# Loading the first expert and normalising four token tiles before the end of the context attention

**Trace summary.** One profiled execution on the slowest core, in us unless ns is written; L12 is line 12 of the kernel. 1 busy time (PEld: TensorE's weight loads), 2 busy tenths in 40 slices (PEclk: granted clock), 3 DMA queues, 4 the chain that ended last, 5 costly groups with the idle time before them and its releaser, 6 DMA issues. The chain is left out here.

```text
span 2405.4 us, 37678 instructions
## 1 busy us (share of the span) xinstructions
PE 2271.8 (94%) x13320; PEld 1902.3 (79%) x13320; DVE 1446.7 (60%) x3266; ACT 1206.1 (50%) x2858; POOL 1169.3 (49%) x1535
## 2 busy tenths in 40 slices
PE   6999999999999999989999999799988889999977
PEld 4888888888888888868888888578867877888856
DVE  5666666666666666666666666632246446666644
ACT  4566666656666666565454444310025336556531
POOL 6666566655666555565344442222056235455432
PEclk9999999999999999999999999899988889999988
DMA  3111111111111001111111110111051011000000
GB/s 107 36 38 38 38 38 38 38 38 38 38 38 34 18 27 47 35 47 62 45 44 44 51 36 0 54 50 39 0 148 45 23 47 31 14 17 14 1 31 36
DMA packets 88590, 94.05 MB, mean 39 GB/s; under 512 B 17776, under 2 KB 65008, under 8 KB 88432
## 3 DMA queue, kind: packets, MB, share of 16 engines
q1 hardware_dynamic: 88432, 91.99, 12.1%
HBM read 85.68 MB, written 6.29 MB: 38 GB/s over the span
## 5 line engine op out<-in xcount | busy, mean ns | idle before, releaser
L540 POOL TENSOR_TENSOR self_probs<-self_probs,self_rsum 128x256 f32<-128x256 f32 x256 | 169.5, 662 | 334.2 <-DVE self_rsum L721 334.2
L192 PE MATMUL quad<-weights_split,hT_hi 128*128 128x512 f32 x768 | 318.9, 415 | 7.1 <-DVE weights_split L815 7.1
L194 PE MATMUL quad<-weights_split,hT_hi 128*128 128x512 f32 x768 | 303.4, 395 | 0.0
L193 PE MATMUL quad<-weights_split,hT_lo 128*128 128x512 f32 x768 | 301.9, 393 | 0.0
L2134 POOL TENSOR_SCALAR latent_probs<-latent_probs,latent_rsum 128x320 f32<-128x320 f32 x128 | 137.6, 1087 | 168.0 <-DVE latent_rsum L2192 168.0
L192 PEld LDWEIGHTS quad<-weights_split,hT_hi 128*128 128x128 f32 x768 | 145.1, 189 | 37.3 <-issue 10.2
L194 PEld LDWEIGHTS quad<-weights_split,hT_hi 128*128 128x128 f32 x768 | 144.7, 188 | 32.8
L706 DVE TENSOR_REDUCE self_top<-quad 128x1 f32<-128x256 f32 x256 | 107.6, 420 | 96.2 <-PE quad L194 92.4
L983 ACT ACTIVATE self_probs<-quad,self_nmax,self_rms_q 128x256 f32<-128x256 f32 x256 | 145.3, 568 | 38.6 <-DVE self_nmax L714 38.5
L193 PEld LDWEIGHTS quad<-weights_split,hT_lo 128*128 128x128 f32 x768 | 145.6, 190 | 20.1
L992 ACT CAST self_probsT_hi<-turns 128x256 fp32r<-128x256 f32 x256 | 95.0, 372 | 96.3 <-PE turns L1196 96.2
(11 more groups left out here) (357 smaller groups left out, 7155.3 us busy)
## 6 DMA issues: line engine op xcount, KB each, us to landing
weights_raw<-in_L_attn_Wq_dram SPq DMA_DIRECT2D x16, 512.0 KB, 3.9
weights_raw<-in_L_attn_Wk_dram SPq DMA_DIRECT2D x16, 512.0 KB, 5.0
weights_raw<-in_L_attn_Wv_dram SPq DMA_DIRECT2D x16, 512.0 KB, 5.9
weights_raw<-in_L_attn_Wo_dram SPq DMA_DIRECT2D x16, 512.0 KB, 6.7
weights_raw<-in_L_xattn_q_dram SPq DMA_DIRECT2D x8, 1024.0 KB, 5.4
context_raw_o<-in_L_xattn_o_dram SPq DMA_DIRECT2D x8, 1024.0 KB, 5.0
experts_raw<-in_L_experts_dram SPq DMA_DIRECT2D x8, 1024.0 KB, 5.1
latent_raw<-in_L_xattn_q_dram SPq DMA_DIRECT2D x4, 768.0 KB, 4.6
```

The lines of the kernel that those rows point to most:

```text
L192: pe.matmul(out, a_hi, b_lo, start=start, stop=False)
L193: pe.matmul(out, a_lo, b_hi, start=False, stop=False)
L194: return pe.matmul(out, a_hi, b_hi, start=False, stop=stop)
L540: pool.tensor_tensor(row, row, rsum[:, u % 4:u % 4 + 1].broadcast_to([P, SEQ]), ALU.mult)\
```

**Old kernel.**

| what | value |
|---|---|
| time, median of 3 (lowest to highest) | 2403.72 us (2396.92 to 2405.94) |
| the profiled execution: its own time, span of its profile | 2407.96 us, 2405.4 us |
| PE busy | 2271.8 us (94%) |
| DVE busy | 1446.7 us (60%) |
| ACT busy | 1206.1 us (50%) |
| POOL busy | 1169.3 us (49%) |
| mean granted TensorE clock | 0.97 |
| PE busy in 1500 to 1520, 1520 to 1540, 1540 to 1560, 1560 to 1580 us | 19.90, 13.65, 11.76, 17.93 us of 20 |
| granted clock in these | 1.00, 0.91, 0.59, 0.99 |

**Reference program.**

```python
x = x + L0_attn(layernorm(x), ...)
x = x + L0_xattn(layernorm(x), ctx, mask, Wq, Wk, Wv, Wo, gq, gk)   # 32 query heads, 8 kv heads of 128, 64 context rows per sequence
x = x + L0_ffn(layernorm(x), gate_w, expert_w)                      # 8 experts of 512 x 512, the best 2 mixed
x = x + L1_attn(...)
x = x + L1_xattn(...)
x = x + L1_ffn(...)

def L0_ffn(x, gate_w, expert_w):
    logits = einsum('bsh,he->bse', x, gate_w)
    topv, topi = top_k(logits, 2)
    w = softmax(topv)
    w_e = einsum('bske,bsk->bse', one_hot(topi, 8), w)
    return einsum('bsh,eho,bse->bso', x, expert_w, w_e)
```

**Change tried.** The first two experts' weights are loaded by the context attention into buffers that the query weights no longer need (`ContextWeights` gets the views, the semaphores and the helpers). In steps (7, 1) and (7, 2) ACT and POOL split the first expert in four pieces. DVE takes the statistics of tile 0 at the end of step (7, 2) and those of tiles 1, 2 and 3 at the end of step (7, 3); POOL makes their scales; in the closing steps ACT normalises them, PE turns tiles 0 and 1 ahead of the weighing of (8, 0) and tiles 2 and 3 ahead of that of (8, 1), and the hi and lo parts are made by ACT and DVE, the lo parts ahead of `add_out`. The experts' block then normalises tiles 4 to 7 alone, and PE goes through expert tile i and the turn of tile i + 4 by turns. It has no split of the first expert left.

```diff
 class ContextWeights:
+        self.raw_experts = take(self.raw, 0, 8, "p (r k n) -> p r k n", r=2, k=KC)
+        self.experts = [Parts(self.wq.hi[:, i], self.wq.lo[:, i]) for i in range(2)]
...
+    def load_expert(self, sp, io, e, par):
+        sp.dma_start(self.raw_experts[:, par, :, :],
+                     io["L0_experts"][ds(e, 1)].rearrange("a (k p) n -> p (a k) n", p=P))\
+            .then_inc(self.expert_loaded[par], 16)
+
+    def high_expert(self, act, k):
+        if k == 0:
+            act.wait_ge(self.expert_loaded[0], 16)
+        act.copy(self.experts[0].hi[:, k, :], self.raw_experts[:, 0, k, :]).then_inc(self.expert_hi_ready, 1)
+
+    def lower_expert(self, pool, k):
+        pool.wait_ge(self.expert_hi_ready, k + 1)
+        pool.tensor_tensor(self.experts[0].lo[:, k, :], self.raw_experts[:, 0, k, :],
+                           self.experts[0].hi[:, k, :].bitcast(F32), ALU.subtract).then_inc(self.expert_ready, 1)
...
 def context_attention(nc, core, ahead, io, name, eps):
+    NEXT_SUMS = {(GROUPS - 1, 2): (0,), (GROUPS - 1, 3): (1, 2, 3)}
...
+        core.next_norm = following = Norm(core, hT)
+        following.banks, following.h_in = core.proj, tok[:, 0:2, :]
...
 (sync, after the loop of loads)
+                sp.wait_ge(wkv_ready, GROUPS * 2)
+                sp.wait_ge(wq_ready, GROUPS * PIECES)
+                for e in range(2):
+                    ahead.load_expert(sp, io, e, e)
...
 (gpsimd, in step)
+                    if static(k) and k == GROUPS - 1 and p in (1, 2):
+                        for piece in range(2 * p - 2, 2 * p):
+                            ahead.lower_expert(pool, piece)
...
                 rest(pool, step)
+                for i in range(TC // 2):
+                    following.scale(pool, i)
...
 (vector, in step)
                     if attend:
                         shift(*before(k, p, 1))
+                    if static(k) and k == GROUPS:
+                        for i in range(2 * p, 2 * p + 2):
+                            following.lo(dve, i)
                     if output:
                         add_out(*before(k, p, 2))
+                    if static(k) and (k, p) in NEXT_SUMS:
+                        for i in NEXT_SUMS[k, p]:
+                            dve.wait_ge(out_free, step_of(k, p) * 2 - 2)
+                            following.statistics(dve, i)
...
 (scalar, in step)
                     if attend:
                         turn_out(*before(k, p, 1))
+                    if static(k) and k == GROUPS and p == 0:
+                        following.normalise(act, 0)
...
                     if output:
                         probs_hi(*before(k, p, 2))
+                    if static(k) and k == GROUPS and p == 0:
+                        following.normalise(act, 1)
                     if project:
                         split_next(k, p, par)
+                    if static(k) and k == GROUPS - 1 and p in (1, 2):
+                        for piece in range(2 * p - 2, 2 * p):
+                            ahead.high_expert(act, piece)
                     if attend:
                         exponentials(*before(k, p, 1))
+                    if static(k) and k == GROUPS:
+                        for i in range(2 * p, 2 * p + 2):
+                            following.hi(act, i)
+                            if p == 0:
+                                following.normalise(act, i + 2)
...
 (tensor, in step)
                         scores(k2, p2, par if p else 1 - par)
+                    if static(k) and k == GROUPS:
+                        for i in range(2 * p, 2 * p + 2):
+                            if i < RING:
+                                pe.wait_ge(item_free, item_use(GROUPS - 1, PAIRS - 1, i)[0] + 1)
+                            following.turn(pe, i)
                     if output:
                         weigh(*before(k, p, 2))
...
-def expert_mixture(nc, core, io, name):
+def expert_mixture(nc, core, ahead, io, name):
...
-        norm = Norm(core, hT)
+        norm = core.next_norm
+        norm.banks, norm.h_in = core.turn, None
...
 (sync)
-                load(0, 0)
...
-                load(1, 1)
...
 (gpsimd)
-                norm.gpsimd(pool)
+                pool.wait_ge(ahead.expert_ready, KC)
+                pool.sem_inc(w_ready, 1)
+                for i in range(EARLY, TC):
+                    norm.scale(pool, i)
...
 (vector)
-                def first_split(i):
-                    if i == 1:
-                        dve.wait_ge(w_hi_ready, 1)
-                        dve.tensor_tensor(w[0].lo[:], raw[:, 0, :, :], w[0].hi[:].bitcast(F32), ALU.subtract)\
-                            .then_inc(w_ready, 1)
-
-                norm.vector(dve, first_split)
+                norm.vector(dve, tiles=range(EARLY, TC))
...
 (scalar)
-                def first_split(i):
-                    if i == 1:
-                        split(0, 0)
-                    if i == 2:
+                def gate_hi(i):
+                    if i == EARLY + 1:
                         act.wait_ge(route.loaded, 32)
                         act.copy(gate.hi[:], raw_gate[:]).then_inc(gate_ready, 1)
 
-                norm.scalar(act, first_split)
+                act.sem_inc(w_hi_ready, 1)
+                norm.scalar(act, gate_hi, tiles=range(EARLY, TC))
...
 (tensor)
-                def early(i):
-
-                    if 0 <= i - LAG < EARLY:
-                        pe.wait_ge(norm.hT_ready, norm.n0 + i - LAG + 1)
-                        pe.wait_ge(w_ready, 1)
-                        expert(0, i - LAG)
-
-                norm.tensor(pe, early)
+                pe.wait_ge(norm.hT_ready, norm.hT_chunks(EARLY))
+                pe.wait_ge(w_ready, 1)
+                for i in range(EARLY):
+                    expert(0, i)
+                    norm.turn(pe, EARLY + i)
                 pe.wait_ge(norm.hT_ready, norm.hT_done)
```

More of the change, by code:

```diff
@@ L135, in __init__ @@
         self.wkv_ready = sem("wkv_ready")
+        self.raw_experts = take(self.raw, 0, 8, "p (r k n) -> p r k n", r=2, k=KC)
+        self.experts = [Parts(self.wq.hi[:, i], self.wq.lo[:, i]) for i in range(2)]
+        self.expert_loaded = [sem(f"expert{i}_loaded") for i in range(2)]
+        self.expert_hi_ready = sem("expert_hi_ready")
+        self.expert_ready = sem("expert_ready")
     def load_context(self, sp, io):
         sp.dma_start(self.raw_ctx, io["ctxT"].rearrange("(k p) n -> p k n", p=P)).then_inc(self.ctx_loaded, 16)
+    def load_expert(self, sp, io, e, par):
[10 more added lines that the diff above has]
+                           self.experts[0].hi[:, k, :].bitcast(F32), ALU.subtract).then_inc(self.expert_ready, 1)
     def load_q(self, sp, io, g):
@@ L2557, in vector @@
         link(dve.tensor_tensor(self.weight[:], self.chosen[:, 0, :, :], self.chosen[:, 1, :, :], ALU.add))
-def expert_mixture(nc, core, io, name):
+def expert_mixture(nc, core, ahead, io, name):
     EARLY = 4
-    LAG = 3
     LOGITS = (EARLY, EARLY + 1)
@@ L2575, in expert_mixture @@
         hT = core.hT
-        raw = sb("raw", [P, 2, KC, D])
-        w = [Pair(nc, ctx, f"{name}_w{i}", [P, KC, D]) for i in range(2)]
+        raw, w, raw_loaded = ahead.raw_experts, ahead.experts, ahead.expert_loaded
         raw_gate = sb("raw_gate", [P, KC, E])
@@ L2580, in expert_mixture @@
         logitsT = sb("logitsT", [E, T])
-        raw_loaded = [sem(f"raw{i}_loaded") for i in range(2)]
         w_hi_ready = sem("w_hi_ready")
@@ L2598, in _ @@
             def _(sp):
-                def load(e, par):
-                    sp.dma_start(raw[:, par, :, :], io["L0_experts"][ds(e, 1)].rearrange("a (k p) n -> p (a k) n", p=P))\
-                        .then_inc(raw_loaded[par], 16)
-                load(0, 0)
                 sp.dma_start(raw_gate[:], io["L0_gate"].rearrange("(k p) e -> p k e", p=P)).then_inc(route.loaded, 16)
                 sp.dma_start(route.ids[:], io["expert_ids"].partition_broadcast(P)).then_inc(route.loaded, 16)
-                load(1, 1)
                 core.clear_spent(sp)
@@ L2610, in _ @@
                         sp.wait_ge(w_ready, i * 2 + par - 1)
-                        load(i * 2 + par, par)
+                        ahead.load_expert(sp, io, i * 2 + par, par)
             @block.gpsimd
@@ L2616, in split @@
                     pool.wait_ge(w_hi_ready, e + 1)
-                    pool.tensor_tensor(w[par].lo[:], raw[:, par, :, :], w[par].hi[:].bitcast(F32), ALU.subtract)\
+                    pool.tensor_tensor(w[par].lo, raw[:, par, :, :], w[par].hi.bitcast(F32), ALU.subtract)\
                         .then_inc(w_ready, 1)
-                norm.gpsimd(pool)
+                pool.wait_ge(ahead.expert_ready, KC)
+                pool.sem_inc(w_ready, 1)
+                for i in range(EARLY, TC):
+                    norm.scale(pool, i)
                 pool.wait_ge(gate_ready, 1)
@@ L2657, in split @@
                         act.wait_ge(out_ready, (e - 1) * TC)
```

(13 more changed lines are left out.)

**After the run.** The edit hardly moved the run time (-0.29%).

The changed kernel takes 2394.93 us (median of 20 runs, 2386.36 to 2402.57); the kernel before takes 2401.14 us beside it (median of 20, 2394.3 to 2408.48). The ratio is 0.9971, with a 95% interval from 0.9962 to 0.9980: 7.0 us less by the ratio (0.0029 x 2401), between 4.8 and 9.1 us by its interval. One execution of the kernel that has the weights' part of the change alone took 5450.9 us, where its ten others took 2397.88 to 2407.08 us, and no ratio contains it.

The account below looks back on a forecast made before the run. The prediction took PE to bound the kernel but wait at the seam: 10.7 us removed there less 4.8 us given back in the closing steps is 5.9 us net, about 0.25%, giving 2398 us, range 2389 to 2405 us.

Parts of the forecast that it names:

- The gap: Between last weighing and first expert product: 12.7 us falls to about 2 us (addition 1.29, block change about 0.3), 10.7 removed.
- The price in the closing steps: Closing steps, where DVE's chain releases PE: 4.8 us given back by statistics, lo parts and four turns.
- first term: Closing steps, DVE: three statistics ahead of the first division, some 0.8 us each with their aggregate, 2.4 us later.
- The other two terms: Closing steps: two lo parts ahead of the addition before the second division, 1 us; four turns ahead of weighings, 1.4 us.
- everything behind the first expert product: Experts' block behind its first product: order as before and PE busy, so the 5.9 us net gain should reach the end.
- The last group: Last group of the context attention: pieces of the split and statistics of tile 0 fall on engines with slack.

**Why the prediction was right.**

The forecast was 2398 us, a gain of 5.9 us or 0.25% that stays within 0.5%. Measured were 2394.93 us and a ratio of 0.9971 (0.9962 to 0.9980), which is 7.0 us.

**The main cause.** PE no longer waits and turns tiles between the last weighing of the context attention and the first expert product. That gap fell from 12.68 to 1.76 us. The closing steps ahead of it grew by 5.09 us, and the first expert product started 5.83 us earlier, counted from PE's last turn of query tiles, a mark that both kernels reach with the same work of PE. Up to the first gate product, the router's, it was 7.02 us earlier, against a measured gain of 7.0 us (4.8 to 9.1 by its interval).

**Both parts are needed.** This was not said in the prediction, and the runs show it. With only the buffers moved, the kernel took 0.9998 of the time before (0.9987 to 1.0009). With the weights loaded and split early but all tiles normalised late, it took 0.9993 (0.9983 to 1.0003), and the gap was still 10.25 us, because PE waited for the turns. With four tiles normalised early but the weights loaded late, it took 1.0008 (0.9997 to 1.0020), the gap was 11.12 us, because load (5.19 us to the start of the hi part), hi part (1.90) and lo part (2.29) stand in a row, and the closing steps had grown all the same. In distances at the seam, from the mark to the first gate product: 48.21 us before, 45.18 with the weights alone, 52.13 with the normalising alone, 41.19 with both. The two alone come to -3.03 and +3.92, a sum of +0.89 us; together they give -7.02. Two chains, each of about 10 us, ran side by side in the gap, and taking away either leaves the other.

**The gap: right.** The prediction said that of the 12.7 us about 2 would stay, the last addition and the change of block, and that 10.7 would go. 1.76 us stayed (addition 1.29 us, 0.32 us until DVE's first operation of the new block, and PE's start 0.15 us after that), and 10.92 went.

**The price in the closing steps: right in sum, and in its first term.** The prediction gave back 4.8 us; measured were 5.09. Its first term, three statistics ahead of the first division on DVE at 2.4 us, measured 2.51; with these statistics put behind the division, the wait of PE fell back from 4.42 to 1.91 us and the first gate product came 2.36 us closer. The other two terms, 1 us for lo parts ahead of the second addition and 1.4 us for the four turns, are 2.4 us together. From the first turn of probabilities to the last addition the two profiles have 16.54 and 19.12 us, which is 2.58 us more.

**How these 2.6 us divide: the forecast of the parts is not borne out, and the sum held with some luck.** In the two profiles the stretch from the first turn of probabilities to the first weighing grew by 3.39 us (2.67 to 6.06), of which 1.85 us are the turns of two tiles and the rest is the half clock in the turn and the scores ahead of them. The second such stretch grew by 0.70 us (2.06 to 2.76), and the wait for the lo parts by 1.2 us (from the end of the first weighing to the second turn of probabilities, 2.9 before and 4.1 after). The two weighings fell by 2.69 us, as they met a higher clock: 4.24 and 4.62 us before, 3.01 and 3.16 after. 3.39 + 0.70 - 2.69 is 1.4, the figure that was forecast for the turns without any of this. Other profiles of the same closing steps divide it otherwise. In the kernel with only the buffers moved, the old steps took 15.85 us, with weighings of 3.02 and 5.49. In the one with tiles normalised early and the weights loaded late, the new steps took 19.67 us, with a first weighing of 4.81 and no more wait for the lo parts than before (2.94). Behind the first term, then, the price was 2.6 to 3.8 us, whichever profiles are paired, and where in these steps it is paid differs with the clock from profile to profile.

**What was missed: the clock behind the seam.** The prediction left everything behind the first expert product unchanged. It was 1.2 us better still, 7.02 at the gate product against 5.83 at the expert product. Before, the granted clock was 0.59 over the 12.7 us gap, and the first expert tile ran into that: 4.6 us at a clock of 0.64. After, PE had just come from a weighing at full clock and waited only 1.79 us; the clock stayed at 1.00, and the first tile took 3.0 us (1546.42 to 1549.39). Up to the first product of the second tile that is 4.76 us before and 3.59 after, 1.17 us less. The other profiles agree: from the first expert product to the first gate product it took 15.82 to 16.58 us in the four with a gap of over 10 us ahead of it, and 14.80 and 14.79 us in the two with a gap of 1.76 us. The two stretches of the profile before:

```profile
1544.50:1557.20 12.70, 4.48 (x17) 2.92 (x17) 9.06 (x16) 7.67 (x11) 6.05 (x20) 0.59 0.46 167
1557.20:1561.80 4.60, 4.60 (x14) 3.65 (x15) 3.33 (x8) 0.83 (x2) 3.10 (x11) 0.64 0.62 232
```

The Trainium skill, "TensorE: Matmul & The Clock Gate", section "What's actually happening", says that a gate sets the array's clock by how busy PE has been of late, at half rate when idle. The trace agrees: 0.50 in a stretch of 5 us in which PE did only turns with waits between them, and 1.00 where it went on.

**The last group: right.** The four pieces of the split (two of them 1.17 us on ACT and 2.99 us on POOL) and the statistics of tile 0 cost PE nothing visible: it was busy for 18.79 of the last 19 us ahead of the mark, before and after.

**Only 7.0 of the 13.7 us between the two profiled spans are shown to be the change's.** They lie at the seam. The mark was reached 4.93 us earlier, but it was also 2.95 us earlier in a profile of a kernel with the same instructions up to there as the kernel before, and 1.36 us apart in two profiles of kernels that share the changed code up to there. Behind the gate product it is 1.7 us, and there two profiles of kernels with the same instructions differ by 9.4 us (830.5 us in the changed kernel, 821.1 with the three statistics put behind the division). Whether a microsecond or so of the rest belongs to the change, these runs don't tell.

**What to carry to other kernels.**

A gap between two stages often holds several chains side by side (load and split of weights; normalising and turning of inputs). Find the length of each from the rows before moving one: taking away one of two equal chains gives little, and moving work into the stage before has its price at once. When work is moved ahead, place it behind the operation that releases the bottleneck engine and not before it; here the seam was 2.36 us shorter with the same three statistics on the other side of a division. Count the distance from a mark that both kernels reach with the same work, as two spans of this kernel can differ by several microseconds ahead of anything that was changed. Before single terms of a few tenths of a microsecond are read from such a distance, look at a second profile of the same instructions: here the old closing steps took 16.54 us in one and 15.85 us in another.

**What the runs showed of the hardware.**

A wait of PE can cost more than itself, since what follows it may run at half clock for some microseconds. The length of the wait doesn't settle it. Sixteen score products took 1.90 us in the running group (at 1520.01 us of the profile before). Behind a wait of 1.91 us, with the same work of PE ahead of it, they took 1.90 us in the profile of the kernel with only the buffers moved, 2.25 in that of the kernel before, and 3.52 in that of the kernel with the three statistics put behind the division. Behind one of 4.42 us they took 3.51 us in both profiles that have it. The lines of the first three:

```profile
1525.50 1.90 PE L1904 MATMUL quad<-context_kT,context_qT 128*128 128x64 f32 x16
```

```profile
1528.45 2.25 PE L1901 MATMUL quad<-context_kT,context_qT 128*128 128x64 f32 x16
```

```profile
1525.26 3.52 PE L1960 MATMUL quad<-context_kT,context_qT 128*128 128x64 f32 x16
```

The granted clock from the turn of probabilities to the first weighing was 1.00, 0.85 and 0.51 in these three profiles. Nor do extra turns at such a place reliably keep slow time off what follows: behind the same turns and the same wait of 4.42 us, the 24 products of the first weighing took 3.01 us in the changed kernel and 4.81 us in the one with the weights loaded late.

DVE was slower while POOL worked. In the timeline of the changed kernel, POOL's two pieces of the split (2.99 us) run beside DVE's softmax steps:

```profile
1503.48 2.99 POOL L158 TENSOR_TENSOR weights_split<-weights_raw,weights_split 128x512 fp32r<-128x512 f32 x2 [7.99 <-ACT weights_split L154]
...
1504.44 0.88 DVE L1671 TENSOR_TENSOR context_logits<-context_logits,context_mask 128x512 f32<-128x512 f32 x1
...
1506.07 0.95 DVE L1677 TENSOR_TENSOR context_logits<-context_logits,context_top 128x512 f32<-128x512 f32 x1
...
1517.74 0.69 DVE L1671 TENSOR_TENSOR context_logits<-context_logits,context_mask 128x512 f32<-128x512 f32 x1
```

The same addition of the mask takes 0.88 us beside the split and 0.69 us one step later. In the three profiles without a split at this place (the kernel before, the one with only the buffers moved, and the one with the weights loaded late) it takes 0.69 us in this step too, and in the other two profiles, which have the split, 0.88 us. The loss is not always so small: in a running group of the kernel before, beside two such operations of POOL, the addition took 1.51 us.

```profile
1410.77 3.00 POOL L1550 TENSOR_TENSOR context_wo_lo<-context_raw_o,context_wo_hi 128x512 fp32r<-128x512 f32 x2
...
1411.10 1.51 DVE L1635 TENSOR_TENSOR context_logits<-context_logits,context_mask 128x512 f32<-128x512 f32 x1
```

The Trainium skill, "SBUF — State Buffer", section "SBUF: two separate sides", says that of a DVE operation with two SBUF inputs and a GpSimd operation that reads SBUF, the one that starts first holds a shared pair of ports for the whole of its instruction while the other waits. The rows bear it out in kind, with 0.19 to 0.82 us more for one operation; they don't settle how long the pair is held. In the changed kernel PE was as busy in this stretch as before (18.79 of 19 us).
